# Images 5 and 6 copied out and added to x by DMA among the ring additions of image 7, and the last ring sum written in two halves

**Profile.** The page is one execution under the profiler, slowest core; times in us unless marked ns, Lnnn a source line. Parts: engine busy times, 40 slices in busy tenths (PEclk is TensorE's granted clock), DMA queues, the critical chain, the costliest instruction groups (busy, mean ns, idle before and its releaser), DMA issues.

```text
span 137.8 us, 1549 instructions
## 1 busy us (share of the span) xinstructions
PE 126.6 (92%) x508; PEld 94.8 (69%) x508; DVE 123.9 (90%) x152; ACT 109.1 (79%) x111; POOL 117.6 (85%) x88
## 2 busy tenths in 40 slices
PE   5896999999999999999999999999999999999620
PEld 5673787877876777777786777687767678577300
DVE  6659799999999999999999999999999999999660
ACT  2259989999999999999999999999999995140000
POOL 6261899999999999999999999999999999999500
PEclk9999999999999999999999999999999999999996
DMA  3999999971025008098988957795779577496596
GB/s 75 273 259 197 195 204 201 182 148 20 2 57 105 0 2 164 5 112 133 193 102 94 190 110 76 76 189 125 76 76 186 128 76 76 87 153 69 116 201 140
DMA packets 35847, 16.78 MB, mean 122 GB/s; under 512 B 34048, under 2 KB 34176, under 8 KB 35456
## 3 DMA queue, kind: packets, MB, share of 16 engines
q0 software_dynamic: 1488, 7.04, 38.0%
q1 hardware_dynamic: 32720, 9.18, 35.8%
q10 hardware_dynamic: 1632, 0.48, 1.8%
HBM read 5.46 MB, written 4.19 MB: 70 GB/s over the span
## 4 chain that ended last, share of the span: by engine, by line
DVE 76%; PE 12%; DMA 3%; issue 3%; ACT 1%; DVEq 1%; ACTq 0%
DVE ACC L602 48%; PE YP L675 10%; DVE ACC L606 7%; DVE ACC L594 7%; DVE F L612 6%; DVE st L492 3%; DMA wp_sb<-in_L_conv_w_proj_dram 3%; PE YP L726 1%; DVE weff L543 1%; DVE stp L498 1%; ACT HI L387 1%; DVEq L97 1%; ACT weff L379 1%; DVE X L636 0%; PE YP L657 0%
## 5 line engine op out<-in xcount | busy, mean ns | idle before, releaser
L317 POOL TENSOR_TENSOR RING_SUM<-RING_SUM,PROD 128x900 f32<-128x900 f32 (+1 forms) x45 | 92.6, 2065 | 3.4
L602 DVE SCALAR_TENSOR_TENSOR ACC<-G,coef,ACC 128x930 f32<-128x930 f32 (+1 forms) x59 | 70.4, 1194 | 1.8
L435 ACT ACTIVATE PROD<-G,coef 128x900 f32<-128x900 f32 (+1 forms) x45 | 44.7, 1057 | 0.0
L675 PE MATMUL YP<-HI,wlo 128*128 128x512 f32 (+1 forms) x144 | 38.3, 419 | 0.0
L675 PE MATMUL YP<-HI,whi 128*128 128x512 f32 (+1 forms) x144 | 36.4, 404 | 1.5 <-DVE HI L570 0.9
L675 PE MATMUL YP<-LO,whi 128*128 128x512 f32 (+1 forms) x144 | 36.9, 407 | 0.0
L675 PEld LDWEIGHTS YP<-HI,wlo 128*128 128x128 f32 x144 | 27.3, 190 | 9.2 <-issue 2.9
L675 PEld LDWEIGHTS YP<-HI,whi 128*128 128x128 f32 x144 | 27.0, 190 | 9.5 <-DVE HI L570 1.4
L675 PEld LDWEIGHTS YP<-LO,whi 128*128 128x128 f32 x144 | 27.2, 190 | 7.7 <-issue 1.0
L397 ACT ACTIVATE G<-X,nbias,rstd 64x1024 f32<-64x1024 f32 x16 | 21.1, 1318 | 0.9 <-DVE nbias L510 0.6
L418 ACT ACTIVATE Y<-YP 64x1024 f32<-64x1024 f32 x14 | 15.3, 1095 | 4.5 <-PE YP L726 4.3
(11 more groups left out here) (62 smaller groups left out, 61.0 us busy)
## 6 DMA issues: line engine op xcount, KB each, us to landing
X<-in_x_dram SPq DMA_DIRECT2D x16, 256.0 KB, 5.9
LO<-G POOLq DMA_DIRECT2D x7, 543.0 KB, 5.3
X<-Y POOLq DMA_DIRECT2D x6, 512.0 KB, 7.2
out_dram<-X SPq DMA_DIRECT2D x12, 256.0 KB, 4.1
out_dram<-X SPq DMA_DIRECT2D x6, 128.0 KB, 3.6
XS<-in_x_dram SPq DMA_DIRECT2D x2, 256.0 KB, 4.2
XS<-in_x_dram SPq DMA_DIRECT2D x1, 512.0 KB, 6.9
out_dram<-X ACTq DMA_DIRECT2D x2, 128.0 KB, 3.3
```

The source lines that it names most:

```text
L317: pool.tensor_tensor(dst, dst, prod(b, k), ALU.add).then_inc(prod_added, 1)
L435: act.activation(prod(b, k), g_tap(b, POOL_OF[b][k + 1]), ACT.Copy, scale=of5(POOL_OF[b][k + 1])).then_inc(prod_ready, 1)
L602: dve.scalar_tensor_tensor(part(ACC, tap), g_tap(b, tap), of5(tap), part(ACC, tap), ALU.mult, ALU.add).then_inc(acc_step, 1)
L675: mm = nc.tensor.matmul(dst, w[:, n, :], src, start=start, stop=False, skip_group_check=True)
```

**Timings so far.**

- time, median of 3 runs: 139.71 us (139.51 to 141.06)
- the profiled execution: its time, its span: 139.66 us, 137.8 us
- busy: PE, DVE, POOL, ACT: 92%, 90%, 85%, 79%
- bytes moved by DMA: 16.78 MB, mean 122 GB/s
- DMA queue q0 (issued by POOL): 7.04 MB, 38.0% of 16 engines
- DMA queue q1 (issued by SyncE): 9.18 MB, 35.8% of 16 engines

**Reference program.**

```python
# x: (8, 32, 64, 64) f32
def _L0_conv_ref(x, w1, w3, w5, w_proj):
    ...
    xd = jnp.concatenate([x[:, :, 0::2, 0::2], x[:, :, 0::2, 1::2], x[:, :, 1::2, 0::2], x[:, :, 1::2, 1::2]], axis=1)
    feats = jnp.concatenate([_dwconv(xd, w1, 1), _dwconv(xd, w3, 3), _dwconv(xd, w5, 5)], axis=1)
    y = jnp.einsum('bchw,oc->bohw', feats, w_proj[:, :, 0, 0])
    ll, lh, hl, hh = jnp.split(y, 4, axis=1)
    # the four quarters are interleaved back into 64 x 64 images: out
    ...
    return out
x = x + _L0_conv_ref(_gn(x), w1, w3, w5, w_proj)
```

**Change tried.** Image 5 is copied to `Y` by ACT ahead of ACT's fifth product of image 7 rather than after all of them, and its accumulation is issued by POOL after POOL's second ring addition of image 7 (index 1) rather than its fifth (index 4). Image 6 is now added by a DMA accumulation too, issued after POOL's sixth addition (index 5), in place of the two POOL instructions, and is stored whole. DVE writes image 7's `F` in two instructions of 16 rows, each with a semaphore, and TensorE's first bank of the last projection waits only for the first.

```diff
--- before.py
+++ after.py
@@ -58,7 +58,8 @@
 HELD = 3
 AREAS = 3
 ADD_X_AT = {(b + AREAS, 0): b for b in range(B - AREAS)}
-ADD_X_AT[(7, 4)] = 5
+ADD_X_AT[(7, 1)], ADD_X_AT[(7, 5)] = 5, 6
+COPY_Y_AT = {(7, 4): 5}
 RING_AFTER_HIGH = {2: 0, 3: 1, 4: 2, 5: 3, 6: 4, 7: 6}
 COMBINE_AT = {(0, 8): (1, 1, 2), (1, 0): (2, 2, PAIRS)}
 RING_AFTER_WLO = {6: 5}
@@ -173,8 +174,9 @@
         acc_step, late_done, f_ready = sem("acc_step"), sem("late_done"), sem("f_ready")
         last_bank = sem("last_bank")
         inner_done, conv_done, y_copied = sem("inner_done"), sem("conv_done"), sem("y_copied")
-        half_added, last_added, stored = sem("half_added"), sem("last_added"), sem("stored")
-        row_added = [sem(f"row_added{b}") for b in range(B - 2)]
+        last_added, stored = sem("last_added"), sem("stored")
+        last_half = sem("last_half")
+        row_added = [sem(f"row_added{b}") for b in range(B - 1)]
 
         def image(tile, b, at, rows):
 
@@ -245,16 +247,13 @@
                 for i in range(2):
                     store_rows(sp, b, i, r0, r1)
 
-            for b in range(B - 2):
+            for b in range(B - 1):
                 sp.wait_ge(row_added[b], 16)
                 store(b, 0, PH)
             for half in range(2):
-                sp.wait_ge(half_added, half + 1)
-                store(B - 2, half * BANK_ROWS, (half + 1) * BANK_ROWS)
-            for half in range(2):
                 sp.wait_ge(last_added, 2 * half + 2)
                 store_rows(sp, B - 1, 0, half * BANK_ROWS, (half + 1) * BANK_ROWS)
-            sp.wait_ge(stored, 16 * (2 * B + 4))
+            sp.wait_ge(stored, 16 * (2 * B + 2))
 
         @block.gpsimd
         def _(pool):
@@ -347,13 +346,6 @@
             for b in range(B):
                 sum_products(b)
 
-            pool.wait_ge(y_copied, 2 * (B - 1))
-            for half in range(2):
-                rows = slice(half * BANK_ROWS, (half + 1) * BANK_ROWS)
-                xr = X[0:HALF, PAIRS - 1, rows, :].rearrange("p h w -> p (h w)")
-                yr = Y[0:HALF, (PAIRS - 1) % 2, rows, :, :].rearrange("p h w j -> p (h w j)")
-                pool.tensor_tensor(xr, xr, yr, ALU.add).then_inc(half_added, 1)
-
         @block.scalar
         def _(act):
             act.dma_start(wp_sb[:, :], wp.rearrange("o c a b -> o (c a b)")).then_inc(wp_loaded, 16)
@@ -430,6 +422,8 @@
                 for k in range(N_PROD[b]):
                     if k == NEXT_IMAGE_AT and b + 1 < B:
                         prepare(b + 1)
+                    if (b, k) in COPY_Y_AT:
+                        copy_y(COPY_Y_AT[b, k])
                     if products_before(b) + k >= PRODS:
                         act.wait_ge(prod_added, products_before(b) + k - PRODS + 1)
                     act.activation(prod(b, k), g_tap(b, POOL_OF[b][k + 1]), ACT.Copy,
@@ -458,7 +452,6 @@
                 if b >= AREAS:
                     copy_y(b - AREAS)
                 products(b)
-            copy_y(B - 3)
             copy_y(B - 2)
             for half in range(2):
                 act.wait_ge(last_added, 2 * half + 2)
@@ -609,7 +602,9 @@
                     if b >= 2:
                         dve.wait_ge(conv_done, b - 1)
                     dve.wait_ge(prod_added, products_before(b + 1))
-                    dve.tensor_tensor(f_image, ACC[:, :, :], RING_SUM[:, b % SUMS, :, :], ALU.add).then_inc(f_ready, 1)
+                    for r0, r1, done in ((0, BANK_ROWS, last_half), (BANK_ROWS, PH, f_ready)) if b == B - 1 else ((0, PH, f_ready),):
+                        dve.tensor_tensor(f_image[:, r0:r1, :], ACC[:, r0:r1, :],
+                                          RING_SUM[:, b % SUMS, r0:r1, :], ALU.add).then_inc(done, 1)
                 else:
                     if b >= 2:
                         dve.wait_ge(conv_done, b - 1)
@@ -717,11 +712,15 @@
 
             def ring(b):
 
-                pe.wait_ge(f_ready, b + 1)
+                if b < B - 1:
+                    pe.wait_ge(f_ready, b + 1)
+                else:
+                    pe.wait_ge(last_half, 1)
                 for bank in range(BANKS):
                     if b == B - 1 and bank == 1:
                         for n in range(N_INNER - HELD, N_INNER):
                             tap_matmuls(b, n, whi, LO, banks=[1])
+                        pe.wait_ge(f_ready, B)
                     cols = slice(bank * 512, (bank + 1) * 512)
                     mm = nc.tensor.matmul(YP[:, b % AREAS, cols], wpT[:, 2, :], F[:, b % 2, cols],
                                           start=False, stop=True, skip_group_check=True)
```

**Forecast.** The prediction took DVE's chain and DMA stores to bound the end. Image 6's accumulation landing near 130 to 131, then 5.1 us of stores, gave an end near 136.9 against 137.8: 0.9 us off, 138.8 us, range 137.8 to 140.1.

**After the run.** New time over old: 1.009, so slower.

| | before | after |
|---|---|---|
| time, median | 139.95 us (139.36 to 157.75, 22 runs) | 141.31 us (140.39 to 142.99, 22 runs) |
| ratio after / before | | 1.009, 95% interval 1.0062 to 1.0117 |
| profiled execution: time, span | 139.66 us, 137.8 us | 141.25 us, 139.5 us |
| DVE ends its last addition | 133.30 us | 132.95 us |
| from there to the end of the span | 4.5 us | 6.55 us |

The ratios leave disturbed runs out (the 157.75 us is one), so they can differ a little from those of the medians.

What follows compares the result with a forecast made beforehand.

Steps and rivals of the forecast that it cites:

- DVE's end moves up by 0.6 us through the split of F: Last projection: its first bank starts after half of F's 1.24 us, moving everything to DVE's end at 133.3 about 0.6 us earlier.
- The end is bound by the bytes of the stores: From 129 to 136 us DMA engines are 92 to 103% busy; with the last stretch they carry 1.57 MB, three images.
- So its stores leave the tail: Image 5's accumulation, issued near 113.4 instead of 119.87, takes its 0.52 MB of stores, 2.5 us, out of the final burst.
- near 130 to 131: Predicted landing, in us, of image 6's accumulation, issued near 122.5, taking about 7.2 us and sharing engines with image 5's stores.
- The stores of images 6 and 7 need 5.1 us from about 131 us: Final burst after image 6's accumulation lands: 1.05 MB at 205 GB/s, 5.1 us, ending near 136.9 against 137.8.
- the 136.9 us of the forecast: Predicted end of the stores of images 6 and 7, against 137.8 in the kernel before.
- the end of 138.9 us that goes with a landing at 133: Span end if image 6's accumulation lands at 133 or later and its stores drag 1.05 MB behind it.
- POOL and ACT don't delay DVE: Before the last F: POOL's image 7 sums end at 124.9, three microseconds ahead; ACT's 2.2 us copy falls several products ahead.
- The strongest way to the other side: Accumulations queue behind each other and stores of images 4 and 5; image 6's lands at 133 or later; slower by over 1%: 0.15.
- The price named, 140.8 us: Predicted kernel time if image 6's accumulation lands at 133 or later, with the span ending at 138.9.

**Why the prediction was wrong.**

The main cause of the measured outcome: adding image 6 by a DMA accumulation, issued at 122.77 us, put 0.52 MB of accumulation ahead of image 5's stores (issued from 123.50 us on). While it moved, those stores stood still (none of their packets moved before 129 us) and took 8.5 us to land in place of 4; then images 5, 6 and 7 were written one after the other, and the last store ended 6.55 us after DVE's last addition rather than 4.5. With that one part taken out and the rest of the change kept, the kernel took 138.27 us against 139.77 (ratio 0.9882, 0.9804 to 0.9959); with that part alone it took 142.54 us against 140.25 (ratio 1.0194, 1.0103 to 1.0284).

The forecast was 138.8 us, 137.8 to 140.1, with slower by over 1% at 0.15; 141.31 us was measured, 0.9% slower where 0.9 us faster was forecast. Point by point:

- **DVE's end moves up by 0.6 us through the split of F.** Right: 5.43 us from F's start to DVE's end became 4.88. But the end of the kernel does not hang on it while the stores bind: with the split alone the ratio was 1.0008 (0.9959 to 1.0057), and the tail after DVE grew from 4.5 to 5.0 us.
- **The end is bound by the bytes of the stores.** Right, and it decides the case. From 130 us on, with the last of an accumulation where one is still moving, the kernel before moved 1.37 MB, the changed kernel 1.57 MB, the one with image 6's accumulation alone 1.68 MB, and the change without that accumulation 0.79 MB. In the last, the tail after DVE is 3.0 us.
- **"So its stores leave the tail", for image 5.** This is the step that failed. It follows for image 5's early issue by itself: that part alone took 138.93 us against 140.25 (ratio 0.9897). It does not follow with image 6's accumulation issued 0.7 us before those stores. The accumulation moved 0.52 MB, and behind it 0.36 MB of image 5 was still to be written at 131 us. The prediction had accumulation and stores share the engines, and charged that to the accumulation, as landing "near 130 to 131". What was held up was mainly the other one: the accumulation landed at 131.6 us, only a little late, and the stores stood behind it. It was late, as far as the packets tell, because it had itself been issued behind image 4's stores, which moved 875 packets beside 17 of it from 124 to 126 us: it took 8.8 us to land, against 7.3 where it was issued with nothing ahead of it. When the accumulation was made to wait until image 5 was stored, image 5's stores landed in 4.2 us, and image 7's first store, issued 2.4 us after the accumulation, took its turn in waiting: none of its packets moved before 135 us.
- **The stores of images 6 and 7 need 5.1 us from about 131 us.** Both of its factors were off. The bytes: 0.36 MB of image 5 was left in front of them, and 1.41 MB at 205 GB/s would have ended at 137.9 us. The rate: 1.41 MB from 131 to 139.5 us is 166 GB/s, and that is the rest. The kernel before had the same there (1.17 MB from 131 to 137.8 us, 171 GB/s), as the last stores run out (80 GB/s in its last 1.8 us). 131 and 5.1 also make 136.1 and not the 136.9 us of the forecast: the 0.8 us between has no source, and the same 0.8 us is in the end of 138.9 us that goes with a landing at 133. Whether SyncE's gaps between issues are behind that rate is not settled: with all of image 7's stores moved to ACT the ratio was 1.0069 (1.0025 to 1.0114), no gain that can be told from the change's own 1.009.
- **POOL and ACT don't delay DVE.** Right: DVE's steps in the changed kernel follow one another within 0.02 to 0.04 us, and ACT's earlier copy of 2.23 us costs nothing.
- **The strongest way to the other side** was two accumulations queueing, behind one another and against the stores of images 4 and 5, until image 6's lands at 133 us or later. They did queue (image 5's took 10.1 us to land behind image 4's), yet image 6's landed at 131.6 us, and the loss came nevertheless. The price named, 140.8 us, was close for a reason only partly right, and the chance given to it too low.

The Trainium skill's page DMA: Bandwidth & Descriptors, in its section Queues, rings and completion order, says that a DMA engine takes turns between its queues packet by packet, draining a whole packet of one before it switches. The packets here are about 8 KB on the accumulations' queue (64 for 0.52 MB) and 250 B on the stores' (2080 for 0.52 MB). If a packet of the profile is one turn, an estimate, equal turns would move one packet of a store for each of an accumulation, and some 32 times the bytes for the latter. The trace does not show such turns. Image 4's stores, issued ahead of image 6's accumulation, moved 875 packets beside 17 between 124 and 126 us; image 5's, issued behind it, none beside 36 between 126 and 129; and where the accumulation was held back, a store of image 7 issued behind it moved none beside 64 between 130 and 135 us. All three fit service in the order of issue. Why the engines serve them so is open; that stores issued after an accumulation wait for it is shown.

**What to carry to other kernels.**

Before an addition is moved from an engine to an accumulating DMA, look at which stores will be issued behind it. Here they waited until it was through, and with the end of the kernel bound by stores, 2 to 3 us of the 4 to 5 us in which it moved came back there. Look also at what was issued ahead of it, as it waits in its turn. An idle engine's 4.7 us near the end can be cheaper than a transfer. And when a change has an early part and a moved part, time them apart: here one gave 1.0%, the other cost 1.9%, and together they looked like a small loss.

**What the runs showed of the hardware.**

- A plain store issued behind a POOL-issued accumulation moved almost nothing until that was through: image 4's two stores took 7.2 us (median) behind one against 3.6 in the kernel before, image 5's 8.5 against 4.0 to 4.2 with none moving, and one store of image 7's first half 5.4 against 2.6 without.
- Stores issued ahead of an accumulation were not stopped by it: 875 packets of them moved beside 17 of the accumulation from 124 to 126 us, and the accumulation took 8.8 us to land, against 7.3 with nothing ahead of it.
- The issue itself grew as well: with stores held, SyncE's two for image 4 filled 3.39 us in place of 1.28. ACT's first for image 7, held as well, took 0.36.
- An accumulation of 0.52 MB within SBUF kept the 16 engines about 100% to 130% busy for 4 to 5 us at 99 to 131 GB/s, while 256-byte-packet stores ran at about 205 GB/s. Per byte it is the dearer of the two.
